# Five products of x and dst_vec moved from GpSimd to VectorE, and blocks 39 and 51 multiplied in split form

**Profile.** One profiled execution on the slowest core, in us unless ns is written; L12 is line 12 of the kernel. 1 busy time (PEld: TensorE's weight loads), 2 busy tenths in 40 slices (PEclk: granted clock), 3 DMA queues, 4 the chain that ended last, 5 costly groups with the idle time before them and its releaser, 6 DMA issues.

```text
span 217.9 us, 2699 instructions; the slowest of 8 cores (216.2 to 217.9 us)
## 1 busy us (share of the span) xinstructions
PE 207.9 (95%) x794; PEld 150.1 (69%) x794; DVE 185.3 (85%) x192; ACT 133.3 (61%) x309; POOL 162.1 (74%) x77
## 2 busy tenths in 40 slices
PE   8999999999999999999999999999999999999940
PEld 6634674675858586767887676858885888888820
DVE  0238899999979699998999999989899999993570
ACT  2236884789667538586665867568729674352470
POOL 0023999789999989797989896979979797950210
PEclk9999999999999999999999999999999999999995
DMA  4999999999999999966584998675636500000033
GB/s 70 219 365 312 344 326 337 316 348 308 338 320 323 314 335 336 302 222 213 142 211 147 254 281 266 196 192 192 199 96 204 181 2 0 3 0 0 0 104 101
DMA packets 14948, 45.85 MB, mean 210 GB/s; under 512 B 1360, under 2 KB 3920, under 8 KB 14928
## 3 DMA queue, kind: packets, MB, share of 16 engines
q1 hardware_dynamic: 14928, 45.62, 66.9%
HBM read 44.57 MB, written 1.05 MB: 209 GB/s over the span
## 4 chain that ended last, share of the span: by engine, by line
PE 79%; POOL 10%; issue 4%; DVE 2%; ACT 2%; DVEq 0%; ACTq 0%; POOLq 0%
PE acc L784 56%; PE acc L798 14%; POOL w_lo L343 6%; PE sum_ps L866 3%; POOL x_work L317 3%; PE row_ps L777 2%; POOL x_lo L324 2%; PE sum_ps L832 1%; ACT res L570 1%; PE acc L880 1%; PE row_ps L832 1%; PE sum_ps L848 1%; PE acc L875 1%; DVE w L601 1%; DVE res L682 0%
## 5 line engine op out<-in xcount | busy, mean ns | idle before, releaser
L343 POOL TENSOR_TENSOR w_lo<-w,w_hi 128x1024 fp32r<-128x1024 f32 x49 | 116.6, 2400 | 16.6 <-DVE x_lo L324 12.6
L601 DVE SCALAR_TENSOR_TENSOR w<-row_ps,node_q,adj_sb 128x1024 f32<-128x1024 f32 x63 | 80.3, 1275 | 6.6 <-PE acc L798 4.9
L527 ACT CAST w_hi<-w 128x1024 fp32r<-128x1024 f32 x50 | 52.3, 1046 | 47.0 <-DVE w L601 44.3
L635 DVE SCALAR_TENSOR_TENSOR sum_ps<-w,node_v,sum_ps 128x1024 f32<-128x1024 f32 x63 | 80.4, 1276 | 0.3
L784 PE MATMUL acc<-w_hi,x_hi 128*128 128x512 f32 x200 | 58.8, 415 | 0.0
L784 PE MATMUL acc<-w_lo,x_hi 128*128 128x512 f32 x200 | 54.0, 391 | 0.1
L784 PE MATMUL acc<-w_hi,x_lo 128*128 128x512 f32 x200 | 53.7, 389 | 0.0
L798 PE MATMUL acc<-w,x_whole 128*128 128x512 f32 x112 | 50.1, 593 | 0.0
L784 PEld LDWEIGHTS acc<-w_hi,x_hi 128*128 128x128 f32 x200 | 37.5, 188 | 12.6 <-issue 5.7
L317 POOL TENSOR_TENSOR x_work<-x_sb,dst_vec 128x1024 f32<-128x1024 f32 (+1 forms) x15 | 34.9, 2327 | 14.1 <-DMA x_sb<-x_quads 14.1
L784 PEld LDWEIGHTS acc<-w_lo,x_hi 128*128 128x128 f32 x200 | 37.3, 188 | 8.9 <-POOL w_lo L343 1.2
(11 more groups left out here) (57 smaller groups left out, 80.7 us busy)
## 6 DMA issues: line engine op xcount, KB each, us to landing
adj_sb<-adj SPq DMA_DIRECT2D x63, 512.0 KB, 10.0
x_sb<-x_quads SPq DMA_DIRECT2D x6, 1024.0 KB, 18.0
x_sb<-x_quads SPq DMA_DIRECT2D x3, 512.0 KB, 13.6
rows_t<-x_rows_t SPq DMA_DIRECT2D x2, 512.0 KB, 9.6
res<-x_rows SPq DMA_DIRECT2D x1, 1024.0 KB, 11.4
out<-res SPq DMA_DIRECT2D x4, 256.0 KB, 3.2
x_sb<-x_quads SPq DMA_DIRECT2D x2, 256.0 KB, 7.6
adj_sb<-adj SPq DMA_DIRECT2D x2, 256.0 KB, 10.3
```

The lines of the kernel that those rows point to most:

```text
L343: ops.tensor_tensor(w_lo[:, b % RING, :], w[:, b % RING, :], w_hi[:, b % RING, :].bitcast(F32), ALU.subtract).then_inc(made, 1)
L527: nc.scalar.copy(w_hi[:, b % RING, :], w[:, b % RING, :]).then_inc(hi_ready, 1)
L601: nc.vector.scalar_tensor_tensor(w[:, b % RING, :], row_ps[:, :], node_q[:, b:b + 1], adj_block(b).bitcast(U32), ALU.max, ALU.min).then_in ...
L635: made = nc.vector.scalar_tensor_tensor(sum_ps[:, :], w[:, b % RING, :], v, sum_ps[:, :], ALU.mult, ALU.add)
```

**Old kernel.**

| | before |
|---|---|
| median of 3 runs | 220.64 us (220.59 to 242.67) |
| profiled execution, its own time | 219.83 us |
| span of that execution, slowest core | 217.9 us (cores 216.2 to 217.9) |
| mean granted TensorE clock, by core | 0.984 to 0.993 |
| busy, PE | 207.9 us (95%), 794 matmuls |
| busy, DVE | 185.3 us (85%) |
| busy, ACT | 133.3 us (61%) |
| busy, POOL | 162.1 us (74%) |
| chain that ended last | PE 79%, POOL 10%, issue 4%, DVE 2%, ACT 2% |

**Reference program.**

```python
def _L0_gnn_ref(x, adj, W, a1, a2):
    h = x @ W.T                                   # x: 8192 x 256
    src = h @ a1
    dst = h @ a2
    e = jax.nn.leaky_relu(src[:, None] + dst[None, :], negative_slope=0.2)
    e = jnp.where(adj == 0, jnp.float32(-9e15), e)   # adj: 8192 x 8192 int32
    attention = jax.nn.softmax(e, axis=1)
    return attention @ h

x = _layernorm(x + _L0_gnn_ref(x, adj, W, a1, a2), axis=-1)
```

**Modification.** Batches 8, 10, 12, 14 and 16 join VEC_DST, and their products are then made by VectorE instead of GpSimd, beside the same block numbers (19, 27, 35, 43, 51). In VectorE's order each product stands directly ahead of the low part of x made at that block number; at block 19 VectorE makes no low part. Blocks 39 and 51 leave WHOLE, which has 12 blocks left, and so are split: each gets a w_hi, a w_lo and three passes, and the x_hi and x_lo of their batches cover four blocks instead of three.

```diff
-SPLIT_LAST = (31, 47,)
+SPLIT_LAST = (31, 39, 47, 51)
 WHOLE = (0, 1, 3, 6, *(b for b in range(7, LAST_WHOLE + 1, 4) if b not in SPLIT_LAST))
...
-VEC_DST = (0, 2)
+VEC_DST = (0, 2, 8, 10, 12, 14, 16)
 X_DST_AT = {2: 2}
 POOL_DST_AT = {2: 3, 5: 4, 7: 5, 11: 6}
...
 for _m in range(FIRST_STEADY, BATCHES):
-    POOL_DST_AT[first_block(_m) - 9] = _m
+    (X_DST_AT if _m in VEC_DST else POOL_DST_AT)[first_block(_m) - 9] = _m
```

**Forecast.** TensorE was taken to bound the kernel where the change acts. Splitting two blocks gains 1.4 us, half of VectorE's shortfall costs 0.7 us, leaving 0.7 us gained: 219.9 us, range 218.7 to 222.0.

**Outcome.** Slower: a run takes 3.2% more time than it did.

The kernel with the change takes 227.21 us (median of 9 runs, 226.65 to 240.97) against 220.55 us, a ratio of 1.0315 with a 95% interval of 1.0296 to 1.0334. That is 6.7 us slower, outside the range of the prediction. Some executions of either kernel fall into a slower state (240.97 us here, 242.67 us before), and every ratio and core span in this document is of the others. The profiled execution took 229.15 us, somewhat more than the median, since its slowest core, core 0, was some 2.8 us behind core 1 already ahead of block 19.

A forecast was written before the change was run, and what follows sets the result against it.

The forecast's parts named there:

- a gain of 0.7 us: Whole kernel: TensorE's gain of 1.4 us less 0.7 us, with half of VectorE's shortfall counted.
- the 1.2 us that such an instruction takes undisturbed: VectorE: each of the five moved products costs 1.2 us, 6 us in all.
- strongest other side: Products collide with GpSimd, VectorE ends 3 to 4 us late, time 223 us; slower by over 2% had chance 0.04.
- some 2 us: VectorE: how long each product colliding with GpSimd would be held, in the case for 223 us.
- 2.4 us less: GpSimd's load: two more low parts, five products fewer, four stands of about 1.2 us; falls by about 2.4 us.
- a few tenths: GpSimd around block 39, where its own product for batch 13 stays: may still be a few tenths us late.
- The gain itself: TensorE's chain: splitting blocks 39 and 51 takes off 2 x 0.71 = 1.4 us, if other engines deliver in time.
- one sum of 4.7 us: VectorE's slack from block 19 on, waiting for whole blocks to leave the ring; taken off its added 6 us.
- a later VectorE: Low parts of x beside GpSimd's work: VectorE finds GpSimd standing more often, regaining some time; half the shortfall counted.

The follow-up runs named there:

- four guarded products: Products of batches 10, 12, 14, 16 moved to VectorE, GpSimd standing beside each; blocks 39, 51 whole; against the kernel before: 222.35 us against 220.1 us, ratio 1.0094.

**Why the prediction was wrong.**

The forecast was a gain of 0.7 us, to 219.9 us; the kernel became 6.7 us slower (ratio 1.0315). The cause is that VectorE and GpSimd hold one another up, and that VectorE got more work than it had idle time for, in three parts. The products are those of x with dst_vec, 128 x 1024 elements each; a w_lo is the low part of a block's weights, which GpSimd makes and TensorE waits for.

**The main one is the product at block 19, beside which GpSimd doesn't stand.** The forecast priced it like the other four, at the 1.2 us that such an instruction takes undisturbed. It took 3.1 us on three cores and 7.2 to 7.3 us on five, and those five ended at 224 to 227 us against 221 us (the one at 227 us was some 2.8 us late already ahead of the product); the slowest core sets the time. With this product alone given back to GpSimd the ratio fell from 1.0315 to 1.0177, and with the product kept and GpSimd made to stand for it the ratio was 1.0177 too, while the cores lay within 1.3 us. So some 1.4%, 3 us, is due to the missing stand and not to VectorE's work. The forecast did name collisions as its strongest other side, with this product as the first example, at 223 us and with a chance of 4% for over 2%. The mechanism was right; its size, "some 2 us" each, is what the low part of x (x_lo) at block 35 lost to one GpSimd instruction (2.90 us instead of 0.94 us). Beside block 19 GpSimd has three w_lo and an x_lo in a row. The product came up during the second of them, and on five cores it waited until all were over: 65.35 + 7.26 = 72.6 us against GpSimd's end at 71.5 us on core 1. GpSimd's rows of the kernel before show that row: three w_lo from 63.18 us for 7.10 us, and an x_lo at 70.25 us behind them.

The Trainium skill, page "SBUF — State Buffer", section "Who interferes with whom", says that a VectorE instruction with two inputs in SBUF and a GpSimd instruction that reads SBUF exclude one another, and that the later one is blocked until the first finishes. The trace agrees on the blocking: 3.1 us is the rest of a 2.4 us w_lo and 1.2 us. It shows more on five cores, where the blocked instruction was passed over by GpSimd's next ones as well.

**The second is the split of blocks 39 and 51, 1.3% alone (1.0098 to 1.0163).** The forecast added GpSimd's work up over the whole run (2.4 us less) and allowed "a few tenths" around block 39. That sum hides the batch: in one with four split blocks and a product of its own GpSimd needs 13.1 us where TensorE needs 10.9 us. The kernel before had two such batches, apart from one another, and TensorE did not wait; with the split alone there are four, the last two in a row. Around block 39 TensorE then waited 0.4 us, the few tenths of the forecast; behind blocks 47 and 51 it waited 2.2 us, for which the forecast had no term. The gain itself was sized rightly, 2.73 us for a split block (10.94 us for four) against 3.43 us for a whole one, but it can be had only where the w_lo arrive. With only the products beside the two split blocks moved to VectorE, the same split ended at 1.0020 (1.0000 to 1.0039), so no forecast gain was left even then, but the loss was mostly gone. Whether two other products would have done as well was not tried. Within the whole change the split weighs less: the five products with both blocks whole were at 1.0264 (1.0239 to 1.0290), 0.5% under the change as a whole.

**The third is the four guarded products, 0.9% alone (1.0063 to 1.0126).** Two steps failed. First, VectorE's idle time was treated as one sum of 4.7 us that any product could use. But 2.0 us of it lay in one wait at 76 us, ahead of the four products, and the rest was spread over the run, so that four products of 1.2 us, 4.8 us, met 2.7 us of idle time. An estimate from these puts VectorE 2.1 us late; the kernel with the four alone took 222.35 us against 220.1 us. From 80 us on VectorE ran there with 0.3 us of pause, and TensorE waited for what came late. Second, a later VectorE was to find GpSimd standing more often and so get time back. In the kernel before, three low parts of x were held, by 5.2 us together (2.4 and 2.9 us instead of 0.9, 2.95 instead of 1.2). After the whole change, on a core whose product at block 19 took 3.1 us, three were held by 2.2 us each, 6.6 us. At block 27 product and low part took 1.2 us each, but at the three others putting the product directly ahead of the low part did not use one stand for both: the product starts before GpSimd has come to its stand, gets in between two w_lo, pushes the second back by 1 us (the two took 5.73 us instead of 4.78 us on core 0), and the low part then waits for that one.

Alone, the three come to 1.7% (product at block 19, on top of the four), 1.3% and 0.9%; together they gave 3.15% and not 3.9%. Taken out of the change, the product at block 19 gives back 1.4% and the split 0.5%; the four products and the split together are 1.0177, against 1.0130 for the split alone. That a late VectorE and a late GpSimd cover one another would explain this, but is argued and not shown. That TensorE bounded the kernel before, and with what durations, held. After the whole change, VectorE set the pace from block 35 to 51: it took 24.4 and 24.7 us for eight blocks without a pause, where TensorE's matmuls would take 22.5 us (an estimate from their durations).

**What to carry to other kernels.**

Moving an instruction to an engine that shares SBUF access with the one that it leaves isn't priced by its undisturbed time. Look at what the other engine issues back to back at that very place, and count all of that row, or make the other stand. Compare busy and idle times by the repeating unit (here the batch of four blocks, 13.1 us against 10.9 us) and not over the run, and look how such heavy units follow one another: two of them apart from one another cost TensorE no wait here, and with four, the last two in a row, it waited 0.4 us and then 2.2 us. With eight cores, something that happens on each core by chance happens on the slowest one nearly always: in each of ten executions at least two cores were among the late ones.

**What the runs showed of the hardware.**

A VectorE tensor_tensor of 128 x 1024 fp32 elements with both inputs in SBUF (1.2 us undisturbed) that came up during the second of four back-to-back GpSimd instructions (2.4, 2.4, 2.4 and 1.9 us) did not get its turn at the next two boundaries on five cores of eight; it ended 1.1 us behind the whole row. On the three others it got in at the next boundary. In the profiled execution the phase hardly differed: the product started at 65.35 us with the row begun at 62.60 us (2.75 us in) on core 1, and at 65.59 us with the row begun at 62.86 us (2.73 us in) on core 4, and took 7.26 and 3.10 us. What decides at the boundary is not shown by these runs. With only the rest of one instruction ahead of GpSimd's stand, it took 3.1 us on all eight cores. In the pairs at blocks 35, 43 and 51 the turns alternate: the product takes 1.2 us, GpSimd's w_lo comes next, and the low part of x that VectorE has ready right behind the product takes 3.4 us instead of 1.2 us.
